# Theta products of a graph convolution as two 64-row tiles in another place, 16-row products in two row groups, subtractions on another engine

**Profiler page.** How to read it: one execution, slowest core, us unless ns; L and a number is a source line. 1 busy time by engine, 2 the same in 40 slices (tenths; PEclk the granted TensorE clock), 3 DMA queues, 4 the chain that set the end, 5 groups by cost and what they waited for, 6 DMA issues and landing times.

```text
span 844.2 us, 20037 instructions
## 1 busy us (share of the span) xinstructions
PE 757.5 (90%) x5469; PEld 637.4 (76%) x5470; DVE 614.5 (73%) x1954; ACT 436.9 (52%) x1063; POOL 252.4 (30%) x241
## 2 busy tenths in 40 slices
PE   1758999999999999822999999999999999999992
PEld 1546777777777777721899889989899898898981
DVE  6943788888888878853577777777777777777773
ACT  2415555555555655411755556666655555555550
POOL 4300022222332222331033333333333333333333
PEclk9979999999999999965999999999999999999996
DMA  9000233222333322316544555455544546546532
GB/s 334 14 26 12 69 117 92 87 90 97 94 112 110 108 87 88 101 63 183 70 75 84 78 87 87 87 86 82 86 85 82 86 84 84 86 81 78 86 58 25
DMA packets 60961, 74.79 MB, mean 89 GB/s; under 512 B 5056, under 2 KB 50496, under 8 KB 60800
## 3 DMA queue, kind: packets, MB, share of 16 engines
q1 hardware_dynamic: 45440, 54.30, 27.5%
q0 software_dynamic: 14400, 19.02, 13.0%
q10 hardware_dynamic: 1088, 1.07, 0.4%
HBM read 48.77 MB, written 25.60 MB: 88 GB/s over the span
## 4 chain that ended last, share of the span: by engine, by line
PE 50%; issue 30%; POOL 8%; DVE 6%; DMA 3%; DVEq 1%; POOLq 1%; ACT 0%; SPq 0%; ACTq 0%
PE bank L551 23%; PE bank L568 23%; POOL xbuf L1121 7%; PE bank L525 2%; DVE work L740 2%; DMA o<-work 1%; DMA wlo_x<-xin 1%; DVE work L716 1%; DMA work<-xbuf 1%; DMA xbuf<-work 1%; POOL work L1109 0%; PE bank L405 0%; POOL o L1159 0%; PE bank L450 0%; POOL work L1155 0%
## 5 line engine op out<-in xcount | busy, mean ns | idle before, releaser
L684 ACT ACTIVATE work<-bank,cst 128x256 bf16<-128x256 f32 x312 | 162.8, 522 | 169.5 <-PE bank L551 169.5
L568 PE MATMUL bank<-whi,work 128*128 x1248 | 206.6, 273 | 1.9 <-issue 1.3
L551 PE MATMUL bank<-wlo_x,whi 128*128 128x256 bf16 x1248 | 207.9, 274 | 0.0
L551 PE MATMUL bank<-wlo_x 128*128 128x256 bf16 x624 | 170.7, 274 | 0.0
L568 PE MATMUL bank<-wlo_x,work 128*128 x624 | 170.1, 273 | 0.0
L685 ACT ACTIVATE bank<-bank,cst 128x256 f32<-128x256 f32 x312 | 156.4, 501 | 0.0
L1049 DVE TENSOR_TENSOR work<-bank,work 128x512 bf16<-128x512 f32 x156 | 104.1, 687 | 58.0 <-ACT bank L685 58.0
L568 PEld LDWEIGHTS bank<-whi,work 128*128 128x128 bf16 x1248 | 121.8, 98 | 16.6 <-issue 2.9
L551 PEld LDWEIGHTS bank<-wlo_x,whi 128*128 x1248 | 122.5, 98 | 14.7
L486 PE MATMUL bank<-work 128*128 128x256 f32 x384 | 90.4, 386 | 0.0
L1155 POOL TENSOR_TENSOR work<-work,mvh 128x2 f32<-128x2 f32 x39 | 33.2, 852 | 186.0 <-DVE work L1067 179.0
(11 more groups left out here) (187 smaller groups left out, 1182.3 us busy)
## 6 DMA issues: line engine op xcount, KB each, us to landing
work<-ebc SPq DMA_DIRECT2D x39, 384.0 KB, 6.8
work<-wall SPq DMA_DIRECT2D x48, 256.0 KB, 3.1
work<-xbuf SPq DMA_DIRECT2D x39, 260.0 KB, 2.6
wlo_x<-xin SPq DMA_DIRECT2D x4, 1024.0 KB, 11.7
cst<-wall SPq DMA_DIRECT2D x16, 256.0 KB, 3.1
o<-wlo_x SPq DMA_DIRECT2D x16, 256.0 KB, 2.2
cst<-pack SPq DMA_DIRECT2D x1, 2033.0 KB, 13.5
xbuf<-pad ACTq DMA_DIRECT2D x4, 260.0 KB, 3.9
```

What stands on the lines that cost most here:

```text
L551: last = pe.matmul(hp, wt[:, col:col + P], xt[q][:, d, :], start=(n == 0), stop=(n == 5))
L568: last = pe.matmul(bank[6 + a][:, 0:N], ht[p][:, c, a * P:(a + 1) * P], wt[:, col:col + N], start=(n == 0), stop=(n == 3 * FC - 1))
L684: act.activation(hhi[q][:, c, :], hp, ACT.Gelu, bias=b)
```

**Timings so far.**

| | before |
|---|---|
| time, median of 3 runs (lowest to highest) | 849.88 us (847.0 to 856.71) |
| profiled execution: its own time, span | 846.04 us, 844.2 us |
| PE busy | 757.5 us, 90% |
| PEld busy (weight loads) | 637.4 us, 76% |
| DVE busy | 614.5 us, 73% |
| ACT busy | 436.9 us, 52% |
| POOL busy | 252.4 us, 30% |
| granted TensorE clock, mean | 0.962 |

**Reference program.**

```python
x = _ln_c(x)                                   # before the convolution; its output is added to x
# temporal attention E[b] (16x16) from x, then, for each batch:
lhs2 = einsum('bnft,t->bnf', x_tat, W1) @ W2   # 256 x 16
rhs2 = einsum('f,bnft->btn', W3, x_tat)        # 16 x 256
S = softmax(V_s @ sigmoid(lhs2 @ rhs2 + b_s))  # 256 x 256
for k in range(3):
    out += einsum('bnft,fo->bnot', einsum('mn,bmn,bmft->bnft', cheb[k], S, x), Theta[k])
sg = relu(out)
y = relu(conv_1x3_over_time(sg, tw) + tb + rw @ x + rb)
x = x + layernorm_over_time(y)
# experts: t + sum of gate * LN(t' + w2[e] @ gelu(w1[e] @ t' + b1[e]) + b2[e]) over the top two of eight, t' = LN(t)
```

**Change tried.** The Theta products are cut in two row halves r: rows 64r to 64r + 63 of the batch are multiplied with the 192 columns of thB that are not zero for them, and the product goes to bank 2 + r for both h. The ones of node tile 0 follow the logits, the ones of node tile 1 follow the y products (before: one after the logits, one after the y products, and both of node tile 1 after the router product). ScalarE's two copies of node tile 0 stand ahead of the exponentials. The staging tile qqs has seven blocks of 16 columns, so that both 16-row operands exist at partitions 0 to 15 and 32 to 47; the two halves of the 16-row product (prod) use these two row groups and write to banks 1 and 5, and sig is formed in two additions. There is one qqs in place of two. The low-part subtractions (split_lo) move from VectorE to GpSimd, after the mean product of the step and ahead of the staging copy and the scatters. Declarations and set-up lines are left out below.

```diff
@@ -115,7 +115,7 @@
         rwB = carve(P)
         twD, twA, twB = carve(P), carve(P), carve(P)
         qq = carve((B + 1) * 64).rearrange("p (b m h t) -> p b m h t", b=B + 1, m=2, h=2)
-        qqs = [carve(96).rearrange("p (h m t) -> p h m t", h=2, m=3) for _ in range(2)]
+        qqs = carve(224).rearrange("p (h m t) -> p h m t", h=2, m=7)
         mu0, rs0, nmr0 = carve(2 * B), carve(2 * B), carve(2 * B)
         xn = [carve(512).rearrange("p (h n) -> p h n", h=2) for _ in range(2)]
...
@@ -386,12 +386,19 @@
                 last.then_inc(s_ee, 1)
 
 
-            def z_part(f, q, nt, h):
-
-                if nt == 1:
-                    pe.wait_ge(s_zc, 4 * f + h + 1)
-                pe.matmul(bank[2 + h][:, 0:KC * P], xn[q][:, h, nt * P:(nt + 1) * P], thB,
-                          start=True, stop=True).then_inc(s_z, 1)
+            thq = thB.rearrange("p (k r c) -> p k r c", k=KC, r=2)
+
+            def z_part(f, q, nt):
+
+                for h in range(2):
+                    for r in range(2):
+                        if nt == 1 and h == 0:
+                            pe.wait_ge(s_zc, 4 * f + r + 1)
+                        zp = bank[2 + r][:, h * KC * 64:(h + 1) * KC * 64].rearrange("p (k c) -> p k c", k=KC)
+                        last = pe.matmul(zp, xn[q][64 * r:64 * r + 64, h, nt * P:(nt + 1) * P],
+                                         thq[64 * r:64 * r + 64, :, r, :], start=True, stop=True)
+                        if h == 1:
+                            last.then_inc(s_z, 1)
 
             def step(f, q):
                 a, f, k, d = batches(f)
@@ -405,7 +412,7 @@
                             last = pe.matmul(bank[1][:, nt * N:(nt + 1) * N], vs[:, jt, nt * P:(nt + 1) * P],
                                              sig[:, jt * N:(jt + 1) * N], start=(jt == 0), stop=(jt == 1))
                     last.then_inc(s_lg, 1)
-                    z_part(f, q, 0, 0)
+                    z_part(f, q, 0)
                 if k is not None:
 
                     pe.wait_ge(s_sg, k + 1)
@@ -416,7 +423,7 @@
                         last = pe.matmul(yp, twA if h == 0 else twB, sg[:, 1 - h, :], start=False, stop=True)
                     last.then_inc(s_y, 1)
                 if f is not None:
-                    z_part(f, q, 0, 1)
+                    z_part(f, q, 1)
 
                     pe.wait_ge(s_p, f + 1)
                     for mt in range(2):
@@ -447,7 +454,7 @@
                     pe.wait_ge(s_xn, a + 1)
                     pe.wait_ge(s_qs, a + 1)
                     for h in range(2):
-                        last = pe.matmul(bank[5][0:3 * T, 0:N], qqs[p][:, h].rearrange("p m t -> p (m t)"), xn[p][:, h, :],
+                        last = pe.matmul(bank[5][0:7 * T, 0:N], qqs[:, h].rearrange("p m t -> p (m t)"), xn[p][:, h, :],
                                          start=(h == 0), stop=(h == 1))
                     last.then_inc(s_lr, 1)
                 if d is not None:
@@ -459,14 +466,12 @@
                             last = pe.matmul(bank[7][:, 2 * C + h * E:2 * C + (h + 1) * E], tnT[:, c, h * P:(h + 1) * P],
                                              rt[:, c, :], start=(c == 0), stop=(c == 1))
                     last.then_inc(s_rl, 1)
-                if f is not None:
-                    z_part(f, q, 1, 0)
-                    z_part(f, q, 1, 1)
                 if a is not None:
 
                     pe.wait_ge(s_lrc, a + 1)
                     for jt in range(2):
-                        last = pe.matmul(bank[1][:, jt * N:(jt + 1) * N], lr[0:T, 1, jt * P:(jt + 1) * P], lr[0:T, 0, :],
+                        at = slice(2 * T * jt, 2 * T * jt + T)
+                        last = pe.matmul(bank[1 if jt == 0 else 5][:, 0:N], lr[at, 1, jt * P:(jt + 1) * P], lr[at, 0, :],
                                          start=True, stop=True)
                     last.then_inc(s_pr, 1)
                 if k is not None:
@@ -604,9 +609,10 @@
                 act.wait_ge(s_wst[j], 16 * (f + 1))
                 act.activation(whi_f[:, bass.ds((4 * f + j) * 512, 512)], stage[j], ACT.Copy).then_inc(s_whi, 1)
 
-            def z_copy(f, nt, h):
-                act.wait_ge(s_z, 4 * f + 2 * nt + h + 1)
-                act.activation(z[:, nt, h].rearrange("p k c -> p (k c)"), bank[2 + h][:, 0:KC * P], ACT.Copy).then_inc(s_zc, 1)
+            def z_copy(f, nt, r):
+                act.wait_ge(s_z, 4 * f + 2 * nt + r + 1)
+                zr = z[:, nt].rearrange("p h k c -> p (h k) c")[:, :, 64 * r:64 * r + 64]
+                act.activation(zr, bank[2 + r][:, 0:KC * P].rearrange("p (g c) -> p g c", c=64), ACT.Copy).then_inc(s_zc, 1)
 
             def step(f, q):
                 a, f, k, d = batches(f)
@@ -615,17 +621,16 @@
                     act.wait_ge(s_out, k + 1)
                     act.activation(sg.rearrange("p h n -> p (h n)"), bank[4][:], ACT.Relu).then_inc(s_sg, 1)
                 if f is not None:
+                    z_copy(f, 0, 0)
+                    z_copy(f, 0, 1)
                     act.wait_ge(s_nm, f + 1)
                     for nt in range(2):
                         last = act.activation(prob[:, nt, :], bank[1][:, nt * N:(nt + 1) * N], ACT.Exp,
                                               bias=negmx[:, nt:nt + 1], scale=0.5, accum_out=esum[:, nt:nt + 1])
                     last.then_inc(s_ex, 1)
-                    z_copy(f, 0, 0)
                 if k is not None:
                     act.wait_ge(s_y, k + 1)
                     act.activation(y.rearrange("p h n -> p (h n)"), bank[5][:], ACT.Relu, bias=biasT).then_inc(s_yc, 1)
-                if f is not None:
-                    z_copy(f, 0, 1)
                 if a is not None:
                     normalise(xn[p], a).then_inc(s_xn, 1)
                 if d is not None:
@@ -633,8 +638,8 @@
                     act.activation(tnT.rearrange("p d k -> p (d k)"), bank[1][:], ACT.Copy).then_inc(s_ttc, 1)
                 if a is not None:
                     act.wait_ge(s_lr, a + 1)
-                    act.activation(lr[0:T, 0, :], bank[5][0:T, 0:N], ACT.Copy)
-                    act.activation(lr[0:T, 1, :], bank[5][2 * T:3 * T, 0:N], ACT.Copy).then_inc(s_lrc, 1)
+                    act.activation(lr[0:3 * T, 0, :], bank[5][0:3 * T, 0:N], ACT.Copy)
+                    act.activation(lr[0:3 * T, 1, :], bank[5][4 * T:7 * T, 0:N], ACT.Copy).then_inc(s_lrc, 1)
                 if k is not None:
                     act.wait_ge(s_cen, k + 1)
...
@@ -906,15 +911,6 @@
                 elif n == 4:
                     ts(vv2, mv2[:, :, 1], 1e-5, None, ALU.add).then_inc(s_mv, 1)
 
-            wlo_f = wlo_x[:, 0:E * WCH * 512]
-            whi_f = whi[:].rearrange("p e c -> p (e c)")
-
-            def split_lo(f, j):
-
-                dve.wait_ge(s_whi, 4 * f + j + 1)
-                at = bass.ds((4 * f + j) * 512, 512)
-                tt(wlo_f[:, at], stage[j], whi_f[:, at], ALU.subtract).then_inc(s_wlo, 1)
-
             def step(f, q):
                 g = f - 3 if not isinstance(f, int) or f >= 3 else None
                 a, f, k, d = batches(f)
@@ -949,9 +945,6 @@
                                   mv2[:, h, 0:1], rsd2[:, h:h + 1], ALU.subtract, ALU.mult)
                     last.then_inc(s_tn, 1)
                 if k is not None:
-                    if not first(k, 3):
-                        dve.wait_ge(s_x1s, 16 * (k - 2))
-                    split_lo(k, 0)
                     dve.wait_ge(s_mean, k + 1)
                     tt(cen, y, bank[6][:, 0:N].unsqueeze(1).broadcast_to([P, 2, N]), ALU.subtract).then_inc(s_cen, 1)
                 if f is not None:
@@ -963,12 +956,12 @@
                 if d is not None:
                     dve.wait_ge(s_rl, d + 1)
                     dve.tensor_copy(lg, bank[7][:, 2 * C:2 * C + 2 * E].rearrange("p (h e) -> p h e", h=2)).then_inc(s_lgc, 1)
-                if k is not None:
-                    for j in range(1, 4):
-                        split_lo(k, j)
                 if a is not None:
                     dve.wait_ge(s_pr, a + 1)
-                    tt(sig, bank[1][:], const("bs"), ALU.add).then_inc(s_t1, 1)
+                    for jt in range(2):
+                        last = tt(sig[:, jt * N:(jt + 1) * N], bank[1 if jt == 0 else 5][:, 0:N],
+                                  const("bs")[:, jt * N:(jt + 1) * N], ALU.add)
+                    last.then_inc(s_t1, 1)
                 dve.drain()
                 if k is not None:
...
@@ -1105,13 +1101,21 @@
                                               ALU.subtract, ALU.mult)
                 last.then_inc(s_xs[3], 1)
 
-            def stage_qq(b, q):
-                pool.tensor_copy(qqs[q][:, :, 0:3:2, :].rearrange("p h m t -> p m h t"),
-                                 qq[:, bass.ds(b, 1)].rearrange("p b m h t -> p (b m) h t")).then_inc(s_qs, 1)
+            def stage_qq(b):
+                for r in range(2):
```

(28 more changed lines are left out.)

**Estimate beforehand.** TensorE, 90% busy, was taken to bound the 18.6 us step. Savings of 1.47 and 0.3 us, less 0.1 to 0.2 given back, made about 1.6 us, times 16, 26 us: likeliest 824 us, range 812 to 845.

**Outcome.** The kernel now needs 1.4% less time.

| | before | changed |
|---|---|---|
| time, median | 850.55 us (4 runs, 847.0 to 856.71) | 838.11 us (4 runs, 834.67 to 844.83) |
| profiled execution: its own time, span | 846.04 us, 844.2 us | 844.83 us, 842.7 us |
| mean granted TensorE clock, profiled execution | 0.962 | 0.942 |
| PE, DVE, ACT, POOL busy | 757.5, 614.5, 436.9, 252.4 us | 750.7, 580.8, 437.2, 327.0 us |

The ratio is 0.9857, 95% interval 0.9812 to 0.9902: 1.4% faster. The profiled execution is the longest of the changed kernel's four, so its span says little of the gain. Its steps say more.

What follows compares the result with a forecast made beforehand.

Steps and rivals of the forecast that it cites:

- sixteen equal ones: Convolution loop: about 16 full steps, each about 1.6 us shorter, 26 us in all.
- the Theta products no longer stand ahead of the 16-row product: Between router product and 16-row product: four Theta passes run earlier, taking 1.47 us a step off the path.
- neighbouring 64-row passes overlap: Theta work on TensorE: pairs in different row halves and banks overlap, about 2.6 us become about 1.6.
- 0.1 to 0.2 us is given back ahead of the transposes: Ahead of the probability transposes and by copies now preceding the exponentials: 0.1 to 0.2 us a step lost again.
- a stall of about 0.5 us of TensorE beside the y products: Beside the y products: TensorE has a stall of about 0.5 us where the earlier Theta passes run.
- the 16-row product in two row groups: 16-row product on TensorE: four passes in about 0.9 us should lose 0.3 us.
- the subtractions are mostly not on the path: VectorE: loses four subtractions of 0.68 us a step, mostly not on the path.
- GpSimd takes 1.1 to 2.9 us for 512 elements: Subtractions on GpSimd: 1.1 to 2.9 us each, 1.2 to 1.5 likelier, hidden up to about 1.6 us.
- The forecast's slow case: GpSimd at 2.9 us a subtraction needs over 20 us a step: about 875 us; slower by over 1% had chance 0.08.
- The rivals: Experiments' other sources for the clock falls, among them GpSimd's work and TensorE having less to do; no chances given.

**Why the forecast had the right direction and twice the size.**

The forecast was 824 us, a gain of 26 us; the change gained 12.4 us (838.11 against 850.55 us, ratio 0.9857). The main cause of the gain is a convolution step of 17.44 in place of 18.60 us at full clock. It needs two things at once: TensorE reaches its products earlier (Theta products in overlapping halves and moved, 16-row product in two row groups), and VectorE is rid of four subtractions a step. The shortfall of 13.6 us has three parts. The step shortened by 1.16 and not by 1.6 us, 6 to 7 us in all. The steps at both ends of the loop did not gain, where the forecast counted sixteen equal ones. And TensorE's mean clock fell from 0.957 (38 later runs of the kernel before) to 0.946.

- **Forecast: the Theta products no longer stand ahead of the 16-row product, 1.47 us.** The stretch from the router product to the 16-row product did shorten by 1.35 us (2.38 to 1.03). But the credit belongs to the halving more than to the place. With the halved products of node tile 1 put back behind the router product the kernel took 839.0 us and the full-clock step was 17.6 us, about 0.15 us more than in the changed kernel. With these products at that old place and in full rows the step was 18.1 us. What is taken out of one wait of TensorE appears in the next, as the stretch from the logits to the probability transposes is also bound by TensorE.
- **Forecast: neighbouring 64-row passes overlap, about 2.6 us of Theta work become 1.6, and 0.1 to 0.2 us is given back ahead of the transposes.** This is the term that was mis-sized. The passes do overlap. But with full-row products at the same places the logits were 6.90 us ahead of the transposes, and with the halves 6.31 us: of these the Theta work is 2.58 and 1.99 us, so 0.6 us was saved, not 1.0. Against the kernel before, 0.57 us was given back there, 0.4 us more than forecast. That is what the step lacks, about 6 to 7 us over 13 to 16 steps. Around each run of 64-row passes the weight loads are idle for 0.33 us ahead and 0.23 us behind, and the matmuls next to the run start later. The Trainium skill has this in "TensorEngine Tiling (Array Packing)", section Key Properties: a change of tiling mode, as against a change of tile, drains TensorE. The gaps in this trace agree with it. The kernel before already showed such idle time around its 16-row product (0.55 us ahead, 0.33 us behind). The forecast also counted on a stall of about 0.5 us of TensorE beside the y products. The weight loads did wait 0.6 us there ahead of the transposes, but by the starts of the matmuls only 0.13 us were free (the last product in front took 0.78 us to the next start, where one without a wait took 0.65).
- **Forecast: the 16-row product in two row groups, 0.3 us.** The stretch to the variance product shortened by 0.25 us (1.05 to 0.80). It ends in a wait of the weight loads for ScalarE's square (0.50 us a step). No run has this part of the change alone, nor the new order of ScalarE's copies.
- **Forecast: the subtractions are mostly not on the path.** Right about the kernel before and wrong about the changed one. With the subtractions moved alone the kernel before did not gain (ratio 1.001, 0.9993 to 1.0027; step 18.62 us). With all of the change but this move the gain was 0.2% (ratio 0.9981; step 18.42 us), as VectorE ran them ahead of the sig additions and of the chain from variance to rstd, and TensorE's loads then waited 1.26 us in a full-clock step for that chain's end. Of 1.16 us a step 0.98 hangs on the move once TensorE is faster. Two limits stood side by side, and the profile before showed only the one in front. The forecast gave all the credit to TensorE's part. That its sum was not hurt is luck: both parts were in the change. VectorE is still close behind in the changed kernel, where the loads of the rstd transposes wait 0.29 us for it in a 17.44 us step.
- **Forecast: GpSimd takes 1.1 to 2.9 us for 512 elements, likelier 1.2 to 1.5.** It took 1.16 us, four in 4.6 us a step, and was hidden. ScalarE waited up to 1.6 us for weights that came later, in time that it had free: behind these copies it waited again, for TensorE. The forecast's slow case, over 20 us a step for GpSimd at 2.9 us each, does not add up: four at 2.9 us, four scatters with their gaps (5.1 us), power and staging (1.1 us) are 18 us, still within a step. The Trainium skill, "GPSIMD Engine Reference", section 3.1, has 4497 ns for a two-input addition of 2048 elements, 2.2 ns each; here it was 2.26 ns, which agrees.
- **The clock was not in the sum.** In its loop the changed kernel has four stretches at 1.2 GHz after 100 us (three of 3.4 us and one of 6.8), where the kernel before had none, and in the first steps 24 us of them, where the kernel before had 10. A short one costs a step 1.6 us (19.03 against 17.44). Over its four runs the time follows the mean clock: 844.8 us at 0.942, 839.4 at 0.944, 836.9 at 0.948, 834.7 at 0.952. What the clock costs in the median was not measured by itself. By difference, 13.6 us missing, less the 6 to 7 us of the step, leave about 7 us for the clock and the ends of the loop. If the three steps there that the forecast counted too many are taken out at 1.6 us each, 3 us are left for the clock.

Where the falls come from is shown in part. In the five kernels that have them they begin between 0.3 us before and 1.2 us after the first pass of the graph convolution (the 6.8 us one 2 us before it), so at the end of or just behind the run of small products between the node means and the graph convolution, with its waits for ScalarE. In the three kernels where full-row Theta products stand in that run (the one before, that with only the subtractions moved, and the changed kernel with node tile 1's products back there in full rows) no fall shows in the loop after the first steps, and the clock is 0.956 to 0.957 in the median. In the five kernels without them it falls at every second to fourth step, with 0.940 to 0.947. The rivals did not hold. GpSimd's work is in one kernel without falls. With the subtractions back on VectorE the falls came at every second step, at a step of 18.42 us at full clock, so they do not need a step much shorter than before. With full-row products elsewhere in the step there were more falls (seven in the loop, 856.4 us). Three added matmuls in the gaps of that run did not help (846.4 us, mean clock 0.940). Single falls also stand among the expert tiles, where that run does not occur (3.4 us at 475.6 us in the changed kernel, 6.8 us at 418.9 us in the one with only the subtractions moved), so it is not their only source. What exactly in the run counts was not separated, nor why halved products at the old place do not do what full rows do; the longer stretch in the first steps was not tried by itself. The falls were read in one profiled execution of each kernel, and only the mean clocks are from all runs, of which the kernel with full rows back at the old place has four, one of them at 0.949.

**What to carry to other kernels.**

Where one engine is nearly full and another's list ends just behind it, neither part of a change pays alone: here the move of the subtractions gave 0.0%, the rest of the change 0.2%, both 1.4%. So ask of each freed engine which chain ends last when it is free, and cost the next limit too. A switch between 64-row and 128-row tiles is to be priced. Without any gaps a run of eight overlapping passes would take half of the 1.29 us of its four full-row passes and save 0.65 us; it saved 0.3, so my estimate of the price is 0.35 us for each run of tiles. Take such a price from the starts of the matmuls: idle time of the weight loads (here 0.55 us for each run) overstates it. And where a rearrangement leaves TensorE a longer run of small products, look at the granted clock in the loop, stretch by stretch.

**What was not expected of the hardware.**

- Halving a matmul by rows gave half of what the overlap alone would have. Two runs of four passes of 384 columns took 2.58 us; as eight passes of 192 in two row halves each they took 1.99 us with what they delay, where half the time would be 1.29.
- The granted clock fell with PE busy 99% of the window by the record (79.59 of 80 us at a mean clock of 0.96). A busy share near one doesn't say that the clock is kept.
- A step 0.7 us longer (18.1 against 17.4 us) cost only 5.4 us in the median, in place of the 9 us of its thirteen full distances: its loop kept the clock at 2.4 GHz after the first steps.
